# Written-out orders of work for each engine, and one PSUM bank for each narrow gate, in a graph network with LSTM windows

## The chip, the cores and the metric

One core of one Trainium2 chip runs the whole program. The metric is device time in microseconds (us) of one launch: 622.24 us, the median of three runs (621.96 to 626.3).

## The reference

The input is `x`, 32 graphs of 256 nodes with 128 features, and one weighted adjacency matrix. Two blocks follow each other, each with a residual sum and a normalisation over the features:

```python
x = layernorm(x + L0(x, adj))
x = layernorm(x + L1(x))
# L0: two graph layers, then LSTMs over windows of 1, 2, 3, 4 nodes
h = relu(adj @ (x @ Wg0 + bg0)); h = relu(adj @ (h @ Wg1 + bg1))
for p in 1..4:                       # windows of p nodes, in place
    last = lstm_last(Wih[p-1], Whh[p-1], windows of h)   # gates i, f, g, o
    h[:, every p-th node] = last
# L1: attention over 256 edges (src, dst), 4 heads
Xq, Xv = x @ W_lin.T, x @ W_val.T
e = a . leaky_relu(Xq[src] + Xq[dst]) + log(adj[src, dst])
attn = softmax of e over the edges with the same src
Y = segment_sum(attn * Xv[dst], src); out = Y @ W_out.T
```

Products that feed the LSTMs are split into a high and a low part (`_hi`, `_lo`), so one product is three matmuls: high x high, high x low and low x high.

## The kernel before

**Groups and pairs.** The 32 graphs are 16 pairs; pairs 0 to 7 are group 0, 8 to 15 group 1. The work of a pair is cut into pieces, named by short words, and each piece has a part on several engines: TensorE (PE), VectorE (DVE), ScalarE (ACT), GpSimd (POOL) and the SyncE queue (SP). Semaphores tie the parts together; each engine takes its own parts strictly one after the other.

**Pieces.** Graph layers of a pair: `x` (split the input), `z` (adjacency product), `h1`, `u`, `h2` (the hidden state, written to `hT_hi`, `hT_lo`). The recurrence: 44 steps for both groups, each a step of one of ten jobs (`JOBS`); a step of a job with windows of 1 to 3 nodes works on two halves (8 columns times 64, two PSUM banks for each gate), one with windows of 4 nodes (`4a`, `4b`) on a single half. A step computes the gates I and G (`first_gates`), F (`forget_gate`) and O (`last_gate`) on PE and ACT, and `candidate`, `cell_part`, `state` on DVE. Edges of a pair: `t` (`turned`, transpose of the state), `y` (residual sum and normalisation), `xh` (high and low part of the result, POOL makes the low one), `gv` (`gathered`, edge ends by a matmul), `q` (`queries`), `v` (`values_of`), `s` (`scores_of`). Softmax of a group over its edges: a chain of DVE scans with two PE transposes (`turn_scores`, `turn_weights`) and one exponential on ACT. Rows of a pair: `vs` (`scaled`, POOL), `ym` (`summed`), `op` (`projected`), then `za`, `zbs`, ... (residual sum and second normalisation) and the store.

**Order.** `make_plan` writes one list of pieces, `PLAN`, and every engine walks the same list (`walk`, line 497), taking the pieces in which it has a part. The list has four stretches: graph layers of group 0, staggered by one pair from layer to layer; the recurrence of group 0 with the graph layers of group 1 spread evenly between its gates; the recurrence of group 1 with the edges, the softmax and the first two rows (`EARLY_ROWS = 2`) of group 0 spread in the same way; and at the end the edges of group 1, staggered by pair, with rows 2 to 7 at six of its rounds and inside the softmax of group 1, and then rows 8 to 15.

**Gates and banks.** Gates have banks 0 to 3 of the eight PSUM banks. Gate number `G`, counted over all steps, takes banks 2*(G % 2) and the next one, whether it needs one or two, and its first matmul waits until ACT has read gate G-2:

```python
        def gate_sum(n, g, kind, low):
            ...
            if kind == 0 and not low:
                ge(pe, gate_sb, G - 1)
```

In `first_gates` (line 1193) the matmuls of I and G alternate: I high, G high, I low, G low, and the same again for the recurrent part. On ACT, `last_gate` (line 722) is the O gate followed by the wait for the cell and its tanh.

**Banks 4 to 7** serve the other pieces: `h2` of group 0 has bank 6 alone, `t` of group 1 alternates between 4 and 7, `q` and `s` of group 1 share bank 2 (so `queries(k)` waits for the scores of k-1).

Of the kernel before, what the change touches and what calls it, by code (L numbers as in the profile page):

```python
# [12 lines left out]
P = 128  # L13
# [25 lines left out]
def lstm_steps(HB):  # L39
# [4 lines left out]
    steps, gates, full = [], 0, 0  # L44
    for n, (grp, job, s) in enumerate(order):
# [5 lines left out]
        st["gate"] = {g: gates + k for k, g in enumerate(names)}  # L51
        gates += len(names)
# [18 lines left out]


def spread(groups, slots):

    at = {s: [] for s in slots}
    for i, g in enumerate(groups):
        at[slots[i * len(slots) // len(groups)]] += g
    return at


def make_plan(STEPS, NK, HK, early_rows):

    plan = []


    for i in range(HK + 4):
        if i < 4:  # L90
            plan.append(("x", i))
        if i < HK:
            plan.append(("z", i))
        for name, lag in (("h1", 1), ("u", 2), ("h2", 3)):
            if 0 <= i - lag < HK:
                plan.append((name, i - lag))
        if i == HK + 1:
            plan.append(("z", HK))
        if i == HK + 2:
            plan.append(("h1", HK))  # L100
        if 0 <= i - 1 < HK or i == HK + 2:
            plan.append(("zs", i - 1 if i - 1 < HK else HK))
        if 4 <= i < HK + 2:
            plan.append(("x", i))
        if 2 <= i < 9:
            plan.append(("wl", i - 2))
        if i == 9:
            plan.append(("keys", 0))
        if 0 <= i - 2 < HK:
            plan += [("h1s", i - 2), ("h1r", i - 2)]  # L110
        if 0 <= i - 3 < HK:
            plan += [("us", i - 3), ("uh", i - 3)]
        if 0 <= i - 4 < HK:
            plan.append(("h2s", i - 4))
    plan += [("h1s", HK), ("su", 0)]


    layers = [[("h1r", HK), ("z", HK + 1), ("zs", HK + 1), ("x", HK + 2)], [("u", HK), ("us", HK)]]
    for k in range(HK + 1, NK + 1):
        a, b, c = [("uh", k - 1)], [], [("h2", k - 1), ("h2s", k - 1)]  # L120
        if k < NK:
            a += [("h1", k), ("h1s", k)]
            b += [("h1r", k)]
            c += [("u", k), ("us", k)]
        if k + 2 < NK:
            a.append(("x", k + 2))
        if k + 1 < NK:
            b += [("z", k + 1), ("zs", k + 1)]
        layers += [a, b, c]
    for i in range(1, 6):  # L130
        layers[i - 1] = [("su", i)] + layers[i - 1]


    graph = []
    for k in range(HK):
        graph.append([("t", k), ("y", k), ("bs", k), ("ba", k)])
    graph[4].append(("pw", 0))
    graph[5].append(("sh4", 0))
    graph[6] += [("ap", 0)]
    graph[7] += [("xh", 0), ("ap", 1)]  # L140
    graph.append([("pw", 1), ("gv", 0), ("gs", 0)])
    graph.append([("q", 0), ("lr", 0), ("xh", 1), ("sh4", 1)])
    graph.append([("v", 0), ("vc", 0), ("ap", 2)])
    for k in range(1, HK):
        graph.append([("gv", k), ("s", k - 1), ("gs", k), ("e", k - 1)])
        graph.append([("q", k), ("lr", k)] + ([("xh", k + 1)] if k + 1 < HK else []))
        graph.append([("v", k), ("vc", k)] + ([("ap", k + 2)] if k + 2 < HK else []))
    graph.append([("s", HK - 1), ("e", HK - 1), ("ln", 0), ("lg", 0), ("st", 0)])
    graph += [[("m0", 0)], [("m1", 0), ("ex", 0)], [("d0", 0)], [("d1", 0)], [("w", 0), ("wt", 0)], [("at", 0), ("vs", 0)]]
    for k in range(early_rows):  # L150
        graph.append([("vs", k + 1), ("ym", k), ("yc", k)])
        graph.append([("op", k), ("za", k), ("zbs", k), ("zba", k), ("zpw", k)])
        if k:
            graph[-2] += [("zsh", k - 1)]
            graph[-1] += [("zap", k - 1)]


    turn = next(n for n, st in enumerate(STEPS) if st["grp"] == 1)
    done = max(n for n, st in enumerate(STEPS) if st["grp"] == 0)

    def slots(a, b):
        return [(n, part) for n in range(a, b) if STEPS[n]["p"] > 1
                for part in (("ig", "f", "o") if STEPS[n]["s"] else ("o",))]

    at = spread(layers, slots(0, turn))
    at.update(spread(graph, slots(done + 1, len(STEPS))))
    for n, st in enumerate(STEPS):
        for part in (("ig", "f", "o") if st["s"] else ("ig", "o")):
            plan.append((part, n))
            plan += at.get((n, part), [])  # L170


    if early_rows:
        plan += [("zsh", early_rows - 1), ("zap", early_rows - 1)]
    row = [early_rows]

    def rows_part(lag):

        k = row[0]
        row[0] += 1  # L180
        parts = []
        if k < HK:
            if k + 1 < HK:
                parts.append(("vs", k + 1))
            parts += [("ym", k), ("yc", k)]
        if early_rows <= k - 1 < HK:
            parts += [("op", k - 1), ("za", k - 1), ("zbs", k - 1), ("zba", k - 1), ("zsq", k - 1)]
        if early_rows <= k - 2 < HK:
            parts += [("zrc", k - 2), ("zsh", k - 2), ("zap", k - 2)]
        return parts  # L190

    for r in range(HK + 5):
        k = HK + r

        def on(lag):
            return HK <= k - lag < NK
        if on(0):
            plan.append(("t", k))
        if on(2):
            plan.append(("gv", k - 2))  # L200
        if on(4):
            plan.append(("s", k - 4))
        if on(3):
            plan += [("q", k - 3), ("v", k - 3)]
        if on(0):
            plan += [("y", k), ("bs", k), ("ba", k), ("sq", k)]
        if on(2):
            plan.append(("gs", k - 2))
        if on(4):
            plan.append(("e", k - 4))  # L210
        if on(3):
            plan += [("lr", k - 3), ("vc", k - 3)]
        if on(1):
            plan += [("rc", k - 1), ("sh", k - 1), ("ap", k - 1), ("xh", k - 1)]
        if r in (0, 1, 2, 9, 10, 11):
            plan += rows_part(r)
    plan += [("lg", 1), ("st", 1)]
    softmax = [[("m0", 1)], [("m1", 1), ("ex", 1)], [("d0", 1)], [("d1", 1)], [("w", 1), ("wt", 1)]]
    for part in softmax:
        plan += part  # L220
        if row[0] < HK + 2:
            plan += rows_part(0)
    plan += [("at", 1), ("vs", HK)]
    while row[0] < HK + 2:
        plan += rows_part(0)


    for i in range(HK + 6):
        k = HK + i

        def on(lag):
            return HK <= k - lag < NK
        if on(-1):
            plan.append(("vs", k + 1))
        if on(0):
            plan.append(("ym", k))
        if on(2):
            plan.append(("op", k - 2))
        if on(1):
            plan.append(("yc", k - 1))  # L240
        if on(3):
            plan.append(("za", k - 3))
        if on(4):
            plan.append(("zrc", k - 4))
        if on(3):
            plan.append(("zbs", k - 3))
        if on(4):
            plan.append(("zsh", k - 4))
        if on(3):
            plan.append(("zba", k - 3))  # L250
        if on(5):
            plan.append(("zap", k - 5))
        if on(3):
            plan.append(("zsq", k - 3))
    return plan


def build(nc, x, adjT, adj, layers, WihT, WhhT, bih, bhh, linear, heads, src, ends, out):
# [21 lines left out]
    EARLY_ROWS = 2  # L280
    PLAN = make_plan(STEPS, NK, HK, EARLY_ROWS)
# [32 lines left out]
    stat = [sb("all", f"stat{i}", [P, TJ, 6]) for i in range(2)]  # L314
    mv = [sb("all", f"mv{g}", [P, HK, TJ, 2]) for g in range(NG)]
# [122 lines left out]
    def bank_s(k):  # L438
        return bank_q(k)[:, 0:2 * NH * ET].rearrange("p (j c) -> p j c", j=ET)
# [57 lines left out]
    def walk(parts):  # L497

        for name, k in PLAN:
            if name in parts:  # L500
                parts[name](k)
# [12 lines left out]
    GRAPH_ORDER = 2 * ET  # L514
# [860 lines left out]
```

## Time and profile before

| | |
|---|---|
| median of three runs | 622.24 us |
| the profiled execution | 621.93 us, of which the span from first to last instruction is 620.0 us |
| PE | busy 513.1 us (83%) in 2596 matmuls, mean granted clock 0.916 |
| DVE | busy 382.7 us (62%) |
| ACT | busy 320.7 us (52%) |
| POOL | busy 90.7 us (15%) |
| DMA | 15.93 MB, 26 GB/s on average |
| chain that ended last | PE 63%, ACT 14%, DVE 14%, issue 4%, POOL 3% |

A granted clock of 1.00 is 2.4 GHz and 0.50 is 1.2 GHz; a value between says how much of a stretch had the higher one. A row of a timeline shows its start, its duration, the engine, the line and what is written from what; in brackets stands how long the engine was idle just before, and what it waited for.

### The profile page before, as it was taken

To read this page: it belongs to the slowest core of one execution; us is meant where nothing else is said; L and a number is where in the kernel's file an instruction comes from. 1 tells how busy PE (TensorE), PEld (TensorE's weight loads), DVE (VectorE), ACT (ScalarE), POOL (GpSimd) and SP (SyncE) were. 2 spreads that over 40 slices of the span, in tenths; PEclk is the share of its full clock that TensorE was granted. 3 is DMA by queue.
4 is the path that set the end of the run, shared out by engine and by line. 5 is a ranking of instruction groups with operands and counts; after the bars stand their busy time and mean duration, and the time that the engine had idled before them with its cause. 6 is when DMAs were issued, how large, how long until landed. Compare 5 with 4: busy or idle time off the path is not lost.

```text
span 620.0 us, 7196 instructions
## 1 busy us (share of the span) xinstructions
PE 513.1 (83%) x2596; PEld 436.5 (70%) x2596; DVE 382.7 (62%) x791; ACT 320.7 (52%) x500; POOL 90.7 (15%) x90
## 2 busy tenths in 40 slices
PE   6986887889999998889999999985779868577194
PEld 6875566769998675568789988763668757466183
DVE  2883675887787666677877665646487432204646
ACT  4662762646565555653556656645245332324347
POOL 4671000000000000000131111100132010010140
PEclk9997998999999999999999999989788776858598
DMA  5520000000000000011110000000011100000103
GB/s 158 166 69 1 2 17 1 17 18 2 17 22 13 1 1 0 1 33 29 41 35 2 1 1 1 0 1 1 1 52 35 51 17 0 1 0 35 51 10 126
DMA packets 9219, 15.93 MB, mean 26 GB/s; under 512 B 1505, under 2 KB 1889, under 8 KB 9185
## 3 DMA queue, kind: packets, MB, share of 16 engines
q1 hardware_dynamic: 9184, 15.49, 8.1%
q8 instruction: 20, 0.33, 0.2%
q14 instruction: 15, 0.11, 0.1%
HBM read 11.29 MB, written 4.19 MB: 25 GB/s over the span
## 4 chain that ended last, share of the span: by engine, by line
PE 63%; ACT 14%; DVE 14%; issue 4%; POOL 3%; DMA 1%; ACTq 0%; SPq 0%; DVEq 0%
PE ps L1091 62%; ACT gate_a L709 5%; ACT gate_c L709 2%; POOL x_lo L645 1%; DVE stat L1056 1%; ACT x L737 1%; DMA wl_raw<-in_WhhT 1%; DVE both_lo L988 1%; DVE x L1048 1%; DVE gate_a L923 1%; ACT x_hi L749 1%; ACT both_hi L755 1%; POOL x_lo L600 1%; ACT gate_c L731 1%; DVE hT_lo L837 1%
## 5 line engine op out<-in xcount | busy, mean ns | idle before, releaser
L1091 PE MATMUL ps<-hT_hi,wl_hi 128*128 128x512 f32 (+2 forms) x252 | 87.6, 410 | 30.0 <-ACT gate_a L709 23.4
L709 ACT ACTIVATE gate_a<-ps,bias_gate 128x512 f32<-128x512 f32 (+3 forms) x68 | 58.2, 856 | 90.1 <-PE ps L1091 87.9
L1091 PEld LDWEIGHTS ps<-hT_hi,wl_hi 128*128 128x128 f32 x252 | 43.6, 192 | 54.3 <-ACT gate_a L709 38.9
L1091 PE MATMUL ps<-hT_hi,wl_lo 128*128 128x512 f32 (+2 forms) x252 | 79.7, 378 | 0.0
L1091 PE MATMUL ps<-hT_lo,wl_hi 128*128 128x512 f32 (+2 forms) x252 | 72.5, 378 | 0.0
L709 ACT ACTIVATE gate_c<-ps,bias_gate 128x1024 f32<-128x1024 f32 (+3 forms) x44 | 38.9, 884 | 52.6 <-PE ps L1091 52.6
L1091 PEld LDWEIGHTS ps<-hT_lo,wl_hi 128*128 128x128 f32 x252 | 46.4, 191 | 8.6 <-DVE hT_lo L942 0.4
L1091 PEld LDWEIGHTS ps<-hT_hi,wl_lo 128*128 128x128 f32 x252 | 46.9, 191 | 6.2
L645 POOL TENSOR_TENSOR x_lo<-x,x_hi 128x512 fp32r<-128x512 f32 x16 | 23.1, 1444 | 157.0 <-ACT x_hi L749 157.0
L1091 PE MATMUL ps<-h_rec_hi,wl_hi 128*128 128x512 f32 (+2 forms) x144 | 44.9, 366 | 0.0
L1091 PE MATMUL ps<-h_rec_hi,wl_lo 128*128 128x512 f32 (+2 forms) x144 | 44.7, 364 | 0.0
L600 POOL TENSOR_TENSOR x_lo<-xs,x_hi 128x512 fp32r<-128x512 f32 x16 | 21.2, 1326 | 139.4 <-ACT x_hi L679 139.4
L1091 PE MATMUL ps<-h_rec_lo,wl_hi 128*128 128x512 f32 (+2 forms) x144 | 40.6, 363 | 0.0
L1091 PE MATMUL ps<-scatter,vs 128*128 128x256 f32 x128 | 36.4, 439 | 4.2 <-POOL vs L655 3.3
L1091 PE MATMUL ps<-gather,x_hi 128*128 128x512 f32 x64 | 25.8, 491 | 16.1 <-POOL x_lo L645 16.1
L709 ACT ACTIVATE gate_b<-ps,bias_gate 128x1024 f32<-128x1024 f32 (+3 forms) x44 | 38.6, 876 | 0.0
L910 DVE TENSOR_TENSOR gate_c<-gate_c,cell 128x512 f32<-128x512 f32 (+3 forms) x24 | 20.6, 860 | 25.8 <-ACT gate_c L709 25.8
L923 DVE TENSOR_TENSOR gate_a<-gate_a,gate_c 128x512 f32<-128x512 f32 (+3 forms) x24 | 20.2, 840 | 26.3 <-ACT gate_c L731 26.3
L923 DVE TENSOR_TENSOR gate_c<-gate_c,gate_a 128x1024 f32<-128x1024 f32 (+3 forms) x20 | 21.0, 1049 | 24.7 <-ACT gate_a L731 24.7
L988 DVE TENSOR_TENSOR both_lo<-ps,both_hi 128x512 fp32r<-128x512 f32 x16 | 11.0, 690 | 39.1 <-ACT both_hi L755 39.1
L1091 PEld LDWEIGHTS ps<-scatter,vs 128*128 128x128 f32 x128 | 27.6, 224 | 9.4 <-POOL vs L655 4.0
L900 DVE TENSOR_TENSOR gate_b<-gate_a,gate_b 128x512 f32<-128x512 f32 (+3 forms) x24 | 20.2, 841 | 22.0 <-ACT gate_b L709 21.7
(177 smaller groups left out, 1148.7 us busy)
## 6 DMA issues: line engine op xcount, KB each, us to landing
xs<-in_x SPq DMA_DIRECT2D x32, 256.0 KB, 2.6
out<-x SPq DMA_DIRECT2D x16, 256.0 KB, 2.0
wl_raw<-in_WihT SPq DMA_DIRECT2D x2, 256.0 KB, 3.3
wl_raw<-in_WihT SPq DMA_DIRECT2D x1, 512.0 KB, 4.4
wl_raw<-in_WhhT SPq DMA_DIRECT2D x1, 512.0 KB, 5.7
adjT_raw<-in_adjT SPq DMA_DIRECT2D x1, 256.0 KB, 2.8
wl_raw<-in_WhhT SPq DMA_DIRECT2D x1, 256.0 KB, 3.9
adj_raw<-in_adj SPq DMA_DIRECT2D x1, 256.0 KB, 2.7
```

Of the source, the lines that this page charges most:

```text
L600: nc.gpsimd.tensor_tensor(x_lo[k % 2][:, :, :, :], xs[k % 2][:, :, :, :], x_hi[k % 2][:, :, :, :].bitcast(F32), ALU.subtract).then_inc(x_s ...
L645: nc.gpsimd.tensor_tensor(x1_lo[k % 2][:, :, :], pair(x1, k), x1_hi[k % 2][:, :, :].bitcast(F32), ALU.subtract).then_inc(x1_split, 1)
L709: nc.scalar.activation(tile[n % 2][:, 0:st["cols"]].rearrange("p (h c) -> p h c", h=k), ps[:, b:b + k, 0:st["sub"]], GATE_FUNC[g], bias=bi ...
L731: nc.scalar.activation(to[:, cols], c[:, cols], ACT.Tanh).then_inc(tanh_ready, 1)
L737: last = nc.scalar.activation(pair(x1, k)[:, g, :], pair(x1, k)[:, g, :], ACT.Identity, bias=pair(shift, k)[:, g:g + 1], scale=pair(rstd, ...
L749: nc.scalar.copy(x1_hi[k % 2][:, :, :], pair(x1, k)).then_inc(x1_high, 1)
L755: nc.scalar.copy(both_hi[k % 2][:, :, :], bank_gv(k)[:, :, 0:E]).then_inc(both_high, 1)
L900: nc.vector.tensor_tensor(gate_b[par][:, cols], gate_a[par][:, cols], gate_b[par][:, cols], ALU.mult).then_inc(in_gate, 1)
L910: nc.vector.tensor_tensor(gate_c[par][:, cols], gate_c[par][:, cols], c, ALU.mult).then_inc(keep_gate, 1)
L923: nc.vector.tensor_tensor(h[:, cols], go[par][:, cols], th[par][:, cols], ALU.mult).then_inc(h_ready, 1)
L988: nc.vector.tensor_tensor(both_lo[k % 2][:, :, :], bank_gv(k)[:, :, 0:E], both_hi[k % 2][:, :, :].bitcast(F32), ALU.subtract).then_inc(bot ...
L1091: return nc.tensor.matmul(out_, lhsT, rhs, start=start, stop=stop, skip_group_check=True)
```

## The change

Three things change. **The order:** `make_plan`, `spread` and `walk` go. Each engine has a list of calls of its own, written out, so that the orders of two engines need no longer agree. `EARLY_ROWS` goes too: all sixteen rows run after the recurrence, with the square root on ACT for each of them (POOL made it for the first two), and `z_stats` has tiles of its own (`zstat`). On SP all reloads of `x` stand ahead of all stores. **Gates and banks:** a gate takes as many banks as it has halves, round the four banks; a step of `4a` or `4b` so takes one bank for each gate, and a gate waits for the last reader of its own banks (`free`). In `first_gates` the recurrent matmuls of I come ahead of those of G, and in a first step (no recurrent part) all of I comes ahead of G. **Other waits:** ACT's tanh of the cell is a piece of its own (`cell_tanh`), as is the copy of the gathered sums; `h2` of group 0 has two banks; `t` of group 1 has one bank instead of two; the scores of group 1 have bank 7, so `queries` of group 1 waits for the leaky part of the pair before instead of its scores.

```diff
+        width = len(subs)
+        for g in names:
+            bank = (bank + width - 1) // width * width % 4
+            st["gate"][g], st["bank"][g] = gates, bank
+            st["free"][g] = max(user[bank:bank + width])
+            gates += 1
+            user[bank:bank + width] = [gates] * width
+            bank += width
...
     def bank_h2(k):
-        return ps[:, 6 if k < HK else 7, :]
+        return ps[:, 6 + k % 2 if k < HK else 7, :]
     def bank_t(k):
-        return ps[:, 6 + k % 2 if k < HK else (4, 7)[k % 2], :]
+        return ps[:, 6 + k % 2 if k < HK else 4, :]
...
             if kind == 0 and not low:
-                ge(pe, gate_sb, G - 1)
+                ge(pe, gate_sb, st["free"][g])
...
             gate_sum(n, GATE_I, 0, False)
-            gate_sum(n, GATE_G, 0, False)
+            if st["s"]:
+                gate_sum(n, GATE_G, 0, False)
...
             gate_sum(n, GATE_I, 0, True)
+            if not st["s"]:
+                gate_sum(n, GATE_G, 0, False)
             gate_sum(n, GATE_G, 0, True)
...
                 gate_sum(n, GATE_I, 1, False)
-                gate_sum(n, GATE_G, 1, False)
                 pe.wait_ge(h_split, st["need_h"])
                 gate_sum(n, GATE_I, 1, True)
+                gate_sum(n, GATE_G, 1, False)
                 gate_sum(n, GATE_G, 1, True)
...
         def queries(k):
             pe.wait_ge(both_split, k + 1)
-            ge(pe, e_ready, k)
+            ge(pe, lr_ready, k)
+            if k < HK:
+                ge(pe, e_ready, k)
...
PE, end of the graph layers of group 0:
+        u_product(5); h2_product(4); h1_product(7); u_product(6); h2_product(5); u_product(7); z_product(8); h2_product(6)
+        h2_product(7); h1_product(8); z_product(9); first_gates(0); last_gate(0); set_up(2); first_gates(1); set_up(3)
...
PE, end of the recurrence, and the edges of group 1:
+        turn_scores(0); first_gates(41); forget_gate(41); last_gate(41); first_gates(42); forget_gate(42); last_gate(42)
+        first_gates(43); forget_gate(43); last_gate(43); turn_weights(0); values_of(6); values_of(7); turned(8); turned(9)
+        summed(0); turned(10); summed(1); projected(0); turned(11); summed(2); turned(12); gathered(8); summed(3)
+        values_of(8); turned(13); projected(1); gathered(9); projected(2); turned(14); queries(8); gathered(10); turned(15)
+        values_of(9); queries(9); summed(4); scores_of(8); values_of(10); gathered(11); scores_of(9); queries(10)
+        values_of(11); gathered(12); projected(3); queries(11); scores_of(10); gathered(13); queries(12); summed(5)
+        scores_of(11); values_of(12); queries(13); gathered(14); projected(4); scores_of(12); values_of(13); queries(14)
+        gathered(15); scores_of(13); scores_of(14); queries(15); values_of(14); scores_of(15); turn_scores(1); projected(5)
+        summed(6); values_of(15); projected(6); summed(7); turn_weights(1); projected(7); summed(8); summed(9); projected(8)
...
ACT, the same stretch:
+        values_out(7); summed(0); deviation(8); deviation(9); summed(1); normal(8); x1_high_part(8); deviation(10)
+        summed(2); normal(9); gathered(8); deviation(11); gathered_sums(8); x1_high_part(9); normal(10); x1_high_part(10)
+        gathered(9); gathered_sums(9); deviation(12); summed(3); queries(8); values_out(8); gathered(10); normal(11)
...
DVE, the same stretch:
+        y_sum(8); y_stats(8); y_sum(9); y_moments(8); y_stats(9); y_sum(10); y_moments(9); y_inverse(8); y_shift(8)
+        y_inverse(9); y_stats(10); normal(8); y_sum(11); z_sum(0); y_shift(9); y_moments(10); y_stats(11); y_moments(11)
+        z_stats(0); y_inverse(10); normal(9); y_sum(12); y_shift(10); gathered(8); y_stats(12); normal(10); z_sum(1)
...
```

## Rows read from the trace of the kernel before

**Rows 1.** Windows by stage: us; busy PE, PEld, DVE, ACT, POOL; clock; DMA share; GB/s.
```profile
0.00:58.80 58.80, 44.85 (x299) 41.27 (x299) 33.05 (x46) 30.11 (x47) 32.50 (x44) 0.94 0.35 103
58.80:300.00 241.20, 215.81 (x1079) 176.99 (x1078) 174.21 (x252) 134.22 (x165) 11.53 (x8) 0.99 0.04 12
300.00:400.00 100.00, 96.07 (x535) 85.35 (x534) 69.53 (x126) 62.29 (x101) 16.22 (x10) 1.00 0.04 11
400.00:453.90 53.90, 41.34 (x179) 32.34 (x179) 28.83 (x55) 23.58 (x36) 4.56 (x4) 0.91 0.00 1
453.90:573.00 119.10, 89.91 (x372) 78.31 (x371) 50.53 (x200) 45.22 (x95) 17.58 (x17) 0.74 0.08 25
573.00:587.50 14.50, 1.78 (x12) 1.40 (x12) 9.42 (x25) 6.59 (x15) 1.09 (x2) 0.54 0.15 55
587.50:620.00 32.50, 23.32 (x128) 20.83 (x128) 17.16 (x92) 18.70 (x45) 7.25 (x7) 0.87 0.17 65
```

**Rows 2.** Waits of PE, whole span: us in total, times, longest.
```profile
PE ps L1300 <- DVE weight L1036: 16.2, 2, 10.9
PE ps L1091 <- POOL x_lo L645: 16.1, 7, 3.7
PE ps L1091 <- DVE hT_lo L837: 8.0, 4, 4.8
PE ps L1091 <- DVE scores L999: 7.0, 7, 1.7
PE ps L1091 <- DVE adjT_lo L802: 5.1, 1, 5.1
...
PE ps L1091 <- issue: 2.6, 1, 2.6
```

**Rows 3.** Waits of PE from 58.8 to 400 us.
```profile
PE ps L1091 <- ACT gate_a L709: 21.1, 28, 2.1
PE ps L1091 <- DVE ends_row L862: 3.2, 1, 3.2
PE ps L1091 <- ACT gate_c L709: 3.0, 8, 0.7
```

**Rows 4.** Timeline of PE: O gate of a step with windows of one node.
```profile
62.72 0.73 PE L1091 MATMUL ps<-hT_hi,wl_hi 128*128 128x512 f32 x2 [0.80 <-ACT gate_a L709]
```

**Rows 5.** Timeline at the end of the recurrence.
```profile
435.91 0.47 PE L1300 MATMUL ps<-ident,weight 64*128 64x64 f32 x2 [5.24 <-DVE weight L1036]
...
439.27 0.69 ACT L709 ACTIVATE gate_c<-ps,bias_gate 128x512 f32<-128x512 f32 x1 [7.47 <-PE ps L1091]
```

**Rows 6.** Timeline: one round of the edges of group 1.
```profile
498.96 1.04 PE L1091 MATMUL ps<-gather,x_hi 128*128 128x512 f32 x2 [1.86 <-POOL x_lo L645]
...
504.62 0.47 PE L1091 MATMUL ps<-both_hi,lin_hi 128*128 128x512 f32 x1 [1.19 <-DVE scores L999]
...
510.17 1.22 PE L1091 MATMUL ps<-gather,x_hi 128*128 128x512 f32 x2 [1.81 <-POOL x_lo L645]
```

**Rows 7.** Timeline of PE at clock 1.00: sixteen transposes, a gather, scores, a row.
```profile
268.84 0.22 PE L1091 MATMUL ps<-ident_r,hT_hi 128*128 128x128 f32 x1
...
272.20 0.68 PE L1091 MATMUL ps<-hT_hi,wl_hi 128*128 128x512 f32 x2
...
401.49 0.62 PE L1091 MATMUL ps<-gather,x_hi 128*128 128x512 f32 x2
...
403.36 0.95 PE L1091 MATMUL ps<-head_raw,lr 128*128 128x4 f32 x8
404.17 0.47 PE L1091 MATMUL ps<-hT_hi,wl_hi 128*128 128x512 f32 x1
...
594.68 1.05 PE L1091 MATMUL ps<-lin_raw,yt 128*128 128x128 f32 x8
595.57 1.89 PE L1091 MATMUL ps<-scatter,vs 128*128 128x256 f32 x8
597.30 1.05 PE L1091 MATMUL ps<-lin_raw,yt 128*128 128x128 f32 x8
```

More of the change, by code:

```diff
@@ L44, in lstm_steps @@
     steps, gates, full = [], 0, 0
+    bank, user = 0, [0] * 4
     for n, (grp, job, s) in enumerate(order):
@@ L50, in lstm_steps @@
         names = (GATE_I, GATE_G, GATE_F, GATE_O) if s else (GATE_I, GATE_G, GATE_O)
-        st["gate"] = {g: gates + k for k, g in enumerate(names)}
-        gates += len(names)
+        st["gate"], st["bank"], st["free"] = {}, {}, {}
+        width = len(subs)
[6 more added lines that the diff above has]
+            bank += width
         full += s > 0
@@ L70, in lstm_steps @@
     return steps, gates
[L73 to L255, printed above, removed]
@@ L314, in build @@
     stat = [sb("all", f"stat{i}", [P, TJ, 6]) for i in range(2)]
+    zstat = [sb("all", f"zstat{i}", [P, TJ, 6]) for i in range(2)]
     mv = [sb("all", f"mv{g}", [P, HK, TJ, 2]) for g in range(NG)]
@@ new lines, in _ @@
+        gathered_sums(13); queries(12); deviation(15); deviation_last(1); gathered(13); x1_high_part(14); result(0)
+        normal(15); values_out(12); queries(13); gathered(14); gathered_sums(14); x1_high_part(15); deviation_last(2)
+        queries(14); deviation_last(3); values_out(13); gathered(15); gathered_sums(15); summed(5); queries(15); result(1)
+        result(2); values_out(14); exponentials(1); summed(6); result(3); summed(7); deviation_last(4); values_out(15)
+        result(4); deviation_last(5); summed(8); deviation_last(6); summed(9); result(5); deviation_last(7); result(6)
@@ L796, in _ @@
+        summed(10); result(7); deviation_last(8); summed(11); deviation_last(9); result(8); summed(12); deviation_last(10)
+        result(9); summed(13); deviation_last(11); result(10); deviation_last(12); summed(14); result(11)
+        deviation_last(13); summed(15); result(12); result(13); deviation_last(14); deviation_last(15); result(14)
+        result(15)
     @block.vector
@@ new lines, in _ @@
+        gathered(4); cell_part(36); scores_out(3); state(36); leaky(4); candidate(37); gathered(5); scores_out(4)
+        cell_part(37); state(37); normal(7); leaky(5); candidate(38); gathered(6); scores_out(5); leaky(6); candidate(39)
+        state(38); scores_out(6); gathered(7); cell_part(39); leaky(7); state(39); scores_out(7); add_logs(0); candidate(40)
+        cell_part(40); maxima(0); shifted(0); state(40); candidate(41); cell_part(41); running_sums(0); state(41)
+        candidate(42); cell_part(42); sums(0); state(42); weights(0); candidate(43); cell_part(43); attn_of(0); state(43)
@@ L1318, in projected @@
             last.then_inc(o_ps, 1)
-        walk({"z": z_product, "h1": h1_product, "u": u_product, "h2": h2_product, "su": set_up, "ig": first_gates,
-              "f": forget_gate, "o": last_gate, "t": turned, "gv": gathered, "q": queries, "v": values_of, "s": scores_of,
-              "st": turn_scores, "wt": turn_weights, "ym": summed, "op": projected})
+        z_product(0); z_product(1); h1_product(0); z_product(2); u_product(0); h1_product(1); z_product(3); h1_product(2)
+        z_product(4); h2_product(0); u_product(1); h1_product(3); z_product(5); u_product(2); h1_product(4); h2_product(1)
@@ L1324, in build @@
+        summed(10); projected(9); summed(11); projected(10); summed(12); projected(11); summed(13); projected(12)
+        summed(14); projected(13); summed(15); projected(14); projected(15)
     stacks["all"].close()
```

194 lines of the change are left out of this document (152 added, 42 removed).

## Prediction

> **What bounds the kernel now.** I read four views: busy time and granted clock by stage, the waits of PE, the chain of waits, and the timeline where the first three point. The stages [rows 1] are the graph layers of group 0 (A, to 58.8 us), the two recurrences with other work between their gates (B, to 400), the end of the second recurrence (C, to 453.9), the edges of group 1 (D, to 573), the softmax of group 1 (E, to 587.5) and rows 8 to 15 (F, to 620). PE is the engine to watch in all of them: in the stretch from 300 to 400 us it is busy 96.07 of 100 us at clock 1.00, and nothing but less PE work could shorten that. The others are not so full. PE's idle time, stage length minus busy time, is 14.0 us in A, 29.3 in B (25.4 to 300, 3.9 after), 12.6 in C, 29.2 in D, 12.7 in E and 9.2 in F; and where it idles most its clock falls too: 0.74 in D. There PE was busy 89.91 us, but at full clock the same work would have taken about 89.91 x 0.74 = 67 us.
>
> So the question is which waits an order of its own takes from PE, and what is late next.
>
> In D the wait is a ring. From one gather to the next are 510.17 - 498.96 = 11.2 us [rows 6]. The queries wait for the scores of the pair before; behind the queries ACT and DVE copy and make the leaky part; only then, in the common list, come normalisation, high part and POOL's low part, and the next gather waits for that. PE lost 16.1 us on that low part in 7 waits and 7.0 us on the scores in 7 [rows 2]: 23.1 of the 29.2.
>
> **A, the first layers.** PE waits 8.0 us for the low part of the state, 4.8 us of it in one piece ahead of the last product [rows 2]: with one bank, `h2(k)` waits until DVE has read pair k-1. With two banks and `u(7)`, `z(8)`, `z(9)` placed around the last products this goes. The 5.1 us before the first matmul stay [rows 2]. At 0.94 the clock costs 44.85 x 0.06 = 2.7 us, so 8.0 + 2.7 = 10.7 us can be had; `z(9)`, twelve matmuls of 256 columns (half of the 512 whose price is in D: 12 x 0.117 = 1.4 us), moves in. DVE is next: 33.05 us of work in some 51, enough room. I take -8; ends -3 (the waits only change their name) and -10.
>
> **B, the recurrences.** Idle 29.3 us, of which three rows are 27.3: 21.1 for ACT's reading of gate I, 3.0 for that of the other gates, 3.2 for DVE's copy inside the set-up [rows 3]. A wait for gate I is 21.1 / 28 = 0.75 us in the mean, 0.80 us in the row ahead of an O gate, which wants gate I's banks [rows 3, 4]. Before, two matmuls (G low) stood between the end of I and that wait; now six. Four matmuls more are 4 x 0.234 = 0.94 us (0.234 = 1.87 us for the eight of a gather [rows 7]), more than the wait. In recurrent steps it is the same count before F; with one half it is two matmuls, 0.47 us, but there the two spare banks take over. The set-up wait gets the gates of step 1 in front of it. I take back 16 of 21.1, 2 of 3.0 and 3.2, plus the 1.4 us of `z(9)`: 22.6. What I add: some 68 pieces of other work are now placed by an order that need not fit the chip. Before, all waits other than the three rows were 2.0 us; I allow 4.6 us more. Sum -18; ends -8 (ACT or DVE, each in series with PE from step to step, becomes the limit instead) and -26. DVE is busy 243.7 of 341.2 us and would be at 75%.
>
> **C, the end of the recurrence.** Idle 12.6 us. PE stands 5.24 us at the transpose of the softmax weights, and the gates behind it in the list stand too; ACT, which they feed, idles 7.47 us [rows 5]. The new list puts that transpose behind the last gate. At 0.91 the clock costs 41.34 x 0.09 = 3.7 us. Rows 0 and 1 leave for D: 2 x (1.73 + 0.89) = 5.2 us [rows 7]. That is 21.5 us at most. Against it: step 43 needs step 42's state, the two are neighbours, and nothing else is left to fill that gap, and the softmax operations of DVE remain between the cells. I keep 7.5 us for this: -14; ends -6 and -19.
>
> **D, the edges of group 1.** Prices at clock 1.00 [rows 7]: sixteen transposes 272.20 - 268.84 = 3.36, so 1.68 for each pair; gather 403.36 - 401.49 = 1.87; queries, three matmuls of 512 columns, 0.70; scores 404.17 - 403.36 = 0.81, values (eight small matmuls too) 0.81; a row 0.89 + 1.73. Eight pairs are 8 x 5.87 = 47.0; the two values left from group 0 1.6; six `summed` and five `projected`, which the new list has ahead of the transpose of the scores, 10.4 + 4.4. Sum 63.4 us of PE work. The head, while DVE ends the last state, is about 3 us as before (2.6 us of wait in the rows [rows 2]). Does the ring go? The new ACT list has the high part of pairs 9 and 10 ahead of the copy of the queries of pair 8, and the queries no longer wait for scores: the gather of pair k+1 hangs on nothing of pair k but the bank, whose readers (two copies, one subtraction) are done about 2 us after it (the first query matmul starts 504.62 - 498.96 = 5.7 us after the gather's [rows 6], less twice 1.87 for the gather at half the clock), while PE has 4 us of other pieces. DVE (50.5 us) and ACT (45.2) have room in 83 us, two more rows with them. One new bond: `t` has one bank, so `turned(k+1)` waits for the sum of pair k on DVE; the list puts 2 to 5 us of other pieces between. I allow 13.6 us of waits and 3 us until the clock is up: 63.4 + 3 + 13.6 + 3 = 83, -36. Ends: -15 (the ring returns in another form, 9.5 us a round) and -46.
>
> Here a rule speaks against the change. First the rows: at 0.895 busy (58.8 to 300) PE kept 0.99, with waits of up to 2.1 us; at 0.75 busy (D) it fell to 0.74 [rows 1, 3]. I take it that D, nearer to 0.8 and with shorter waits, keeps the upper level. The Trainium skill, "TensorE: Matmul & The Clock Gate", section "A second HAM failure mode: psum-queue depth-cycling", says that a kernel that goes round its PSUM banks idles briefly between groups of matmuls so often that the clock swings between its two levels. By that rule the clock would stay where it was; this is a rival below.
>
> **E and F.** The chain of DVE between the two transposes of the scores lasts as long; rows 5 to 7 now fill PE inside, but the end is set by the chain (10.9 us of wait for the weights [rows 2]): 0, ends -2 and +2. Rows 8 to 15 cost PE 8 x 2.62 = 21 of 32.5 us as before, but what DVE and ACT still owe of rows 4 to 7 falls into F: +2, ends -1 and +6.
>
> **At nothing.** SP's stores stand behind all reloads; the last reload waits for the sum of pair 14, and ACT's first result stands behind the square root of pair 15, so that cover is whole; without it a store would be late by one round. POOL loses two powers, ACT gains two square roots of four columns.
>
> **Sum.** -8 - 18 - 14 - 36 + 0 + 2 = -74. The profiled execution took 621.93 us (its span and 1.9 around it), 0.3 under the median: 621.9 - 74 = 548 us. The ends hardly fall together; the forecast's own range is 532 to 566.
>
> **Rivals.**
> - *The clock stays down in D* (the rule above). D becomes 63.4 / 0.74 + 3 + 13.6 = 102 us, -17 instead of -36: 567 us. For it: D has the most changes of bank. Against it: the row from 58.8 to 300. 0.12.
> - *A second ring in D*, through the single bank of `t` and DVE's list, which has square roots of ACT ahead of the next sum. A round of 9.5 us instead of 11.2 saves 13: 621.9 - 8 - 18 - 14 - 13 + 2 = 571 us. Against it: the pieces between. 0.10.
> - *PE all but full*: -9 - 24 - 17 - 46 + 0 = -96, 526 us. For it: from 300 to 400 it was 96% busy with such a mixture. 0.10.
> - *Slower: other work stops the gates.* In B and C some 28 pieces of layers and 40 of edges stand in PE's list between gates; one that is late holds every gate behind it, and the recurrence has no slack. From 1.1 us for each of 68 pieces the 74 us are used up; at 1.3 us it is 621.9 - 74 + 88 = 636 us. For it: two orders that no longer agree can do this at any piece. Against it: 2.0 us of such waits in B before, with the same pieces. 0.06.
> - *The lists bring no other order where it counts*, ACT limits the gates and the ring returns unchanged: about 618 us. 0.04.
>
> **Numbers.** The forecast has 0.58. From 528 to 584 us lie the forecast, the rival of the clock, most of the second ring and a third of the full PE: 0.82. Under 1% (6 us) a measurement of this kernel cannot be told from no change: faster 0.90, same 0.04, slower 0.06.
>
> **What would show it.** Right: PE's wait for the low part falls from 16.1 to under 4 us and that for gate I from 21.1 to under 7; the first gate matmul comes at about 51 us; one of the two waits for the softmax weights is gone; from the last gate to the transpose of the scores of group 1 about 83 us at a clock over 0.9. Wrong: a new first row in PE's waits of over 15 us (the second ring, or gates behind late pieces), or 0.74 again in D.

## The result

The changed kernel takes **500.04 us** in the median of four runs (498.23 to 503.4), the kernel before 622.1 us beside it: ratio 0.803 [0.797, 0.810], 122 us less. Forecast were 74 us less, 548 us, with a range from 528 to 584: the sign and the four larger places (A to D) were right, the size was not, and the two last stages fell where 0 and +2 us were forecast.

The page after, busy time and its share of the span, and from the 40 slices the rows of PE and of the granted clock:

```profile
span 496.7 us, 7182 instructions
PE 472.9 (95%) x2596; PEld 412.1 (83%) x2596; DVE 369.0 (74%) x789; ACT 321.6 (65%) x507; POOL 88.4 (18%) x86
PE   5999999999999999999999999998997899998894
PEclk9999999999999999999999999999998899999998
```

The two kernels' mean granted clocks give the shortest account: busy time times granted clock is the time that the work would take at full clock. Before, PE was busy 513.1 us at 0.916: 470 us of work at full clock. Now it is 472.9 at 0.990: 468 us. The work has stayed. What went is PE's idle time (620.0 - 513.1 = 106.9 before, 496.7 - 472.9 = 23.8 now, so 83 us) and the time that the lower clock cost (43 before, 5 now, so 38 us); together 121 of the 123.3 us by which the profiled spans differ.

By stage, cut at marks that both kernels have: the first gate matmul, the transpose of the scores of group 0, the last gate matmul, the transposes of scores and of weights of group 1, and the first scatter after them. In the kernel after:

```profile
0.00:48.18 48.18, 42.54 (x312) 39.85 (x313) 32.68 (x48) 30.75 (x48) 34.43 (x44) 1.00 0.43 132
48.18:365.25 317.07, 314.40 (x1655) 270.50 (x1654) 241.04 (x387) 206.22 (x276) 27.19 (x18) 1.00 0.04 12
365.25:386.65 21.40, 18.87 (x75) 14.54 (x73) 17.59 (x29) 13.12 (x19) 0.00 (x0) 0.92 0.00 0
386.65:457.43 70.78, 67.45 (x379) 60.76 (x378) 46.40 (x189) 40.18 (x88) 18.39 (x16) 0.98 0.09 27
457.43:468.04 10.61, 8.13 (x53) 7.02 (x53) 9.61 (x24) 8.56 (x17) 1.10 (x2) 1.00 0.21 75
468.04:496.70 28.66, 21.49 (x128) 19.46 (x128) 21.72 (x117) 22.79 (x61) 7.25 (x7) 0.94 0.29 111
```

The rows of the kernel before that answer to the second, third and fourth of these (its [rows 1], and with them the forecast, end B at 400 us, so B and C are best read together: 32 us less were forecast, 55.8 measured):

```profile
58.88:414.42 355.54, 324.30 (x1676) 272.68 (x1675) 251.91 (x389) 204.80 (x278) 27.75 (x18) 0.99 0.04 11
414.42:453.27 38.85, 28.21 (x107) 21.34 (x108) 20.59 (x39) 14.91 (x21) 3.93 (x4) 0.88 0.00 1
453.27:573.03 119.76, 90.54 (x377) 78.94 (x376) 50.53 (x200) 45.62 (x95) 18.21 (x17) 0.74 0.08 25
```

| stage | before, us | after, us | change | forecast (ends) |
|---|---|---|---|---|
| A | 58.9 | 48.2 | -10.7 | -8 (-3, -10) |
| B, to the transpose of the scores | 355.5 | 317.1 | -38.4 | -18 (-8, -26) |
| C, from there to the last gate | 38.8 | 21.4 | -17.4 | -14 (-6, -19) |
| D | 119.8 | 70.8 | -49.0 | -36 (-15, -46) |
| E | 14.5 | 10.6 | -3.9 | 0 (-2, +2) |
| F | 32.5 | 28.7 | -3.8 | +2 (-1, +6) |

PE's waits in the whole span. Before, beside [rows 2]:

```profile
PE ps L1091 <- ACT gate_a L709: 23.4, 30, 2.1
```

After:

```profile
PE ps L1021 <- DVE adjT_lo L686: 4.9, 1, 4.9
PE ps L1021 <- DVE h_rec_hi L822: 3.2, 2, 2.5
PE ps L1021 <- ACT gate_a L534: 1.5, 1, 1.5
PE ps L1239 <- DVE weight L921: 1.4, 1, 1.4
```

The first was forecast to stay. Of the 23.4 us for gate I in 30 waits one of 1.5 is left. The low part of the edges (16.1 in 7) has no row in the stretch of D at all.

### The profile page after: what moved, and what is told of

The parts are those of the page before. It is cut to its first block, busy times and chain, and to the rows that moved or that the text cites. A ratio compares the mean times of both kernels' runs of the same rounds, so it can differ in the third digit from the quotient of the medians.

```text
span 496.7 us, 7182 instructions
## 1 busy us (share of the span) xinstructions
PE 472.9 (95%) x2596; PEld 412.1 (83%) x2596; DVE 369.0 (74%) x789; ACT 321.6 (65%) x507; POOL 88.4 (18%) x86
## 4 chain that ended last, share of the span: by engine, by line
PE 86%; ACT 5%; DVE 4%; DMA 2%; issue 1%; POOL 1%; ACTq 0%; SPq 0%; DVEq 0%; POOLq 0%
PE ps L1021 86%; DMA xs<-in_x 2%; POOL x_lo L419 1%; DVE gate_a L807 1%; ACT gate_c L534 1%; ACT gate_a L534 0%; ACT x_hi L504 0%; DVE u_lo L714 0%; ACT gate_c L559 0%; DVE zstat L939 0%; DVE cell L798 0%; DVE x L933 0%; DVE gate_c L795 0%; DVE h_rec_hi L822 0%; ACT L613 0%
## 5 line engine op out<-in xcount | busy, mean ns | idle before, releaser
L1021 PE MATMUL ps<-hT_hi,wl_hi 128*128 128x512 f32 (+2 forms) x252 | 82.9, 391 | 2.0 <-ACT gate_a L534 1.5
L1021 PE MATMUL ps<-hT_lo,wl_hi 128*128 128x512 f32 (+2 forms) x252 | 74.8, 374 | 0.0
L1021 PE MATMUL ps<-h_rec_lo,wl_hi 128*128 128x512 f32 (+2 forms) x144 | 44.7, 365 | 0.0
L419 POOL TENSOR_TENSOR x_lo<-xs,x_hi 128x512 fp32r<-128x512 f32 x16 | 23.1, 1445 | 102.2 <-ACT x_hi L504 102.0
L464 POOL TENSOR_TENSOR x_lo<-x,x_hi 128x512 fp32r<-128x512 f32 x16 | 21.5, 1346 | 100.7 <-ACT x_hi L577 100.7
L1021 PEld LDWEIGHTS ps<-h_rec_hi,wl_hi 128*128 128x128 f32 x144 | 26.4, 190 | 7.9 <-issue 4.0
L1021 PE MATMUL ps<-scatter,vs 128*128 128x256 f32 x128 | 31.7, 394 | 0.6 <-POOL vs L474 0.6
L785 DVE TENSOR_TENSOR gate_b<-gate_a,gate_b 128x512 f32<-128x512 f32 (+3 forms) x24 | 21.2, 882 | 13.5 <-ACT gate_b L534 13.5
L1021 PEld LDWEIGHTS ps<-h_rec_lo,wl_hi 128*128 128x128 f32 x144 | 26.3, 190 | 3.9 <-DVE h_rec_lo L826 0.5
L474 POOL TENSOR_TENSOR vs<-values,attn 128x512 f32<-128x512 f32 x16 | 16.7, 1051 | 71.9 <-ACT values L596 58.3
L1021 PEld LDWEIGHTS ps<-h_rec_hi,wl_lo 128*128 128x128 f32 x144 | 26.4, 190 | 3.7
```

Source lines behind the costliest of these rows:

```text
L419: nc.gpsimd.tensor_tensor(x_lo[k % 2][:, :, :, :], xs[k % 2][:, :, :, :], x_hi[k % 2][:, :, :, :].bitcast(F32), ALU.subtract).then_inc(x_s ...
L464: nc.gpsimd.tensor_tensor(x1_lo[k % 2][:, :, :], pair(x1, k), x1_hi[k % 2][:, :, :].bitcast(F32), ALU.subtract).then_inc(x1_split, 1)
L474: nc.gpsimd.tensor_tensor(vs[k % 2][:, :, :].rearrange("p g (h d) -> p (g h) d", h=NH), values[g][:, kk].rearrange("p g (h d) -> p (g h) d ...
L785: nc.vector.tensor_tensor(gate_b[par][:, cols], gate_a[par][:, cols], gate_b[par][:, cols], ALU.mult).then_inc(in_gate, 1)
L1021: return nc.tensor.matmul(out_, lhsT, rhs, start=start, stop=stop, skip_group_check=True)
```

## The experiments

Twelve kernels ran. The theory: the forecast's places are right, and each wait goes almost wholly. The rivals: one part carries all of it, or the clock does. "Before" beside each is the same kernel on the same chip: 621.3 us for the first four, 622.8 for the next four, 622.3 for the last four.

**1. The gate part alone, and the changed kernel without it.**

```diff
-        st["gate"] = {g: gates + k for k, g in enumerate(names)}
...
+            bank = (bank + width - 1) // width * width % 4
+            st["gate"][g], st["bank"][g] = gates, bank
...
-            gate_sum(n, GATE_G, 0, False)
+            if st["s"]:
+                gate_sum(n, GATE_G, 0, False)
...
```

> The kernel before, in its common order, with the gate part of the change alone: banks by width and I ahead of G. If PE's waits for the readers of the gates are a loss of their own (24 us of idle time in B, and about 0.2 us more for each of the 36 waits because the stream of matmuls has to fill again): 590 to 602 us, and PE's waits for gate_a and gate_c under 8 us together. If the orders of the engines are what counts and the gate part only moves the waits to ACT or DVE: 612 to 622 us.

Measured: 601.77 us, ratio 0.969 [0.962, 0.976], **-19.5 us**. The time is in the range of the first case; its sign is not quite, for PE still waits 10.3 + 0.5 us for the two gates in B, not under 8.

The same lines the other way, with the lists of the change kept:

> The changed kernel without the gate part: its own orders, but every gate takes a pair of banks in turn and I and G alternate as before. If the waits for the readers of the gates are a loss of their own: 515 to 530 us, with 15 us or more of PE waiting for gate_a and gate_c. If free orders cover those waits with other work: 500 to 506 us.

Measured: 543.35 us, ratio 0.877 [0.868, 0.886]: **+43 us** on the changed kernel, beyond the ranges of both cases. So the gate part is worth twice as much under the lists of the change. Waits of PE in B, first with the gate part alone, then with the lists alone:

```profile
PE ps L1099 <- ACT gate_a L717: 10.3, 13, 2.2
PE ps L1099 <- DVE ends_row L870: 3.0, 1, 3.0
PE ps L1099 <- DVE hT_hi L946: 2.0, 2, 1.2
```

```profile
PE ps L1013 <- ACT gate_a L526: 24.6, 32, 4.6
PE ps L1013 <- ACT gate_c L526: 3.3, 6, 1.1
```

The banks and the order of the matmuls take 28 waits to 13; the lists alone leave them at 32; both together leave one.

**2. The common order under everything else.** The changed kernel, with `make_plan` and `walk` put back, and the banks and waits of the change kept. The first two rows stay behind the recurrence; ACT's tanh stands directly behind its O gate again:

```diff
...
-        z_product(0); z_product(1); h1_product(0); z_product(2); u_product(0); h1_product(1); ...
+    def walk(parts):
+        for name, k in PLAN:
+            if name in parts:
+                parts[name](k)
...
```

> The changed kernel with all its banks, waits, gate order and split pieces, but every engine again walks the one common list of before (with the first two rows after the recurrence, like all others). If the written orders are the larger part (ring of the edges, weights' transpose in front of gates, drained layers): 575 to 605 us. If the banks and waits are the larger part: 510 to 545 us.

Measured: 589.74 us, ratio 0.950 [0.944, 0.956]. The low part of the edges is waited for again, 16.9 us in 8 waits, and D takes 105.6 us: the banks alone don't break the ring, the order does. The window of D:

```profile
431.50:537.10 105.60, 80.69 (x370) 71.11 (x369) 48.59 (x188) 43.78 (x91) 18.77 (x16) 0.82 0.08 23
```

**3. One line of the common order moved: the ring of D.** In the rounds of group 1 in the list of the kernel before, normalisation and high part of a pair (k-1) go ahead of the copies and the leaky part of the pairs in front of it (k-2 to k-4):

```diff
+        if on(1):
+            plan += [("rc", k - 1), ("sh", k - 1), ("ap", k - 1), ("xh", k - 1)]
         if on(2):
             plan.append(("gs", k - 2))
...
-        if on(1):
-            plan += [("rc", k - 1), ("sh", k - 1), ("ap", k - 1), ("xh", k - 1)]
```

> The kernel before with one line of its list moved: in the rounds of the edges of group 1 the normalisation and the high part of pair k-1 stand ahead of the leaky part and the values of pair k-3. If the ring through the common list is what holds a round at 11.2 us: PE's wait for the low part falls from 16 to under 4 us, a round to 7.5 to 8.5 us, the granted clock of the stage rises, 590 to 602 us. If the scores' wait and the banks hold it: the wait moves to the scores, 615 to 622 us.

Measured: 603.33 us, ratio 0.971 [0.964, 0.979], just above the range of the first case. D falls from 119.8 to 99.6 us. The wait for the low part is gone from PE's rows in D, and the next one behind it grew from 7.0 us [rows 2], so a round still takes up to 9.7 us (gathers at 496.82 and 506.48), not 7.5 to 8.5:

```profile
PE ps L1091 <- DVE scores L999: 11.5, 7, 3.1
```

The changed kernel's banks for `q`, `s` and `t` of group 1 added to that, so that the queries no longer wait for scores:

```diff
-        return ps[:, 6 + k % 2 if k < HK else (4, 7)[k % 2], :]
+        return ps[:, 6 + k % 2 if k < HK else 4, :]
...
-        return bank_q(k)[:, 0:2 * NH * ET].rearrange("p (j c) -> p j c", j=ET)
+        return (bank_q(k) if k < HK else ps[:, 7, :])[:, 0:2 * NH * ET].rearrange("p (j c) -> p j c", j=ET)
...
-            ge(pe, e_ready, k)
+            ge(pe, lr_ready, k)
+            if k < HK:
+                ge(pe, e_ready, k)
...
```

> The kernel before with the moved normalisation (as in b_ring) and with the banks and waits of the change in the edges of group 1: scores in bank 7, queries wait for the leaky part, one bank for the transposes. If the scores' wait of 11.5 us, into which the ring's wait turned in part, is a loss of its own: 588 to 596 us. If it only passes to the next wait of the common order: 600 to 606 us, as b_ring.

Measured: 588.54 us, ratio 0.945 [0.943, 0.948], and D is 81.2 us. The windows of D, first with the line moved, then with the banks too:

```profile
457.30:556.90 99.60, 79.89 (x378) 71.04 (x376) 50.03 (x200) 44.84 (x95) 18.30 (x17) 0.83 0.09 30
```

```profile
458.51:539.75 81.24, 72.03 (x378) 64.36 (x376) 49.79 (x200) 44.07 (x95) 18.33 (x17) 0.92 0.12 36
```

The clock in D goes with the waits: 0.74, 0.83, 0.92, and 0.98 in the changed kernel, at idle times of 29.2, 19.7, 9.2 and 3.3 us (stage length less PE's busy time), while the work stays the same (66 to 67 us at full clock). The sum of the idle time alone doesn't set it: in experiment 2, D has 24.9 us of it and a clock of 0.82. One line and three banks, without any list of its own, bring 38.6 of D's 49 us.

**4. The two halves of the gate part under the lists of the change.** Without the banks:

```diff
...
-                ge(pe, gate_sb, st["free"][g])
+                ge(pe, gate_sb, G - 1)
...
```

> The changed kernel with the banks of before (every gate takes a pair in turn); I ahead of G stays. The steps with two halves take the same pairs as with the new rule, so only the 4a and 4b steps can lose. If most of the 43 us that the gate part was worth lies in the single banks of those steps: 520 to 535 us. If it lies in I ahead of G: 502 to 512 us.

Without I ahead of G:

```diff
-            if st["s"]:
-                gate_sum(n, GATE_G, 0, False)
+            gate_sum(n, GATE_G, 0, False)
...
```

> The changed kernel with I and G alternating as before; the banks by width stay. If I ahead of G carries most of the 43 us: 520 to 540 us, with PE's waits for gate_a over 15 us. If the single banks carry it: 500 to 510 us.

Measured: 519.39 us, ratio 0.832 [0.827, 0.837], and 517.97 us, 0.832 [0.828, 0.837]. Neither half carries most of the 43 us: both times lie just under the ranges for that. Each is worth 18 to 19 us on the changed kernel when it is taken out last, and 24 to 25 when it is put in first (from 543.35).

**5. The tanh on ACT.** In 23 of 44 steps the changed kernel's ACT has other pieces between a step's O gate and its tanh, in 12 of them gates of the next step. Here the tanh follows at once, as before, in all steps but step 7:

```diff
...
-        first_gates(1); last_gate(1); first_gates(2); cell_tanh(1); last_gate(2); cell_tanh(2); first_gates(3); last_gate(3)
+        first_gates(1); last_gate(1); cell_tanh(1); first_gates(2); last_gate(2); cell_tanh(2); first_gates(3); last_gate(3); cell_tanh(3)
...
```

> The changed kernel with ACT's tanh of the cell put back directly behind the O gate for every step but step 7 (it moves some twenty of the 44). If ACT, standing at the tanh until DVE has the cell, is what left 10 us of gate waits in the common order: 506 to 520 us. If the order of the tanh does not matter: 498 to 502 us.

Measured: 506.77 us, ratio 0.815 [0.811, 0.818]: **+6.7 us**, and the waits for gate I are 4.9 us in 7 instead of 1.5 in 1.

**6. All parts in the common order.** Gate part, moved line and the three banks together, on the kernel before (edits as in 1 and 3):

> The kernel before, in its common order, with all three parts taken alone so far: the gate part, the line of normalisation moved ahead of the queries, and the banks of q, s and t of the edges. Alone the first gave -19.5 us (601.77 against 621.32) and the other two -34.3 us (588.54 against 622.79). Theory, the parts work in different stages and one common order can hold them: 622 - 19.5 - 34.3 = 568 us (565 to 573), and what is left to the changed kernel's 500 us, about 68, is what orders of each engine's own bring beside that. Rival 1, in the common order ACT or DVE takes over as the limit once PE's waits go: 575 to 590 us. Rival 2, the parts need one another, as gate part and own orders did (taken out of the changed kernel the gate part cost 43 us, twice what it gave alone): under 563 us. Stage from the last gate to the transpose of the scores of group 1: 74 to 84 us by the theory (81.2 in the kernel with the edges alone).

Measured: 569.97 us, ratio 0.916 [0.911, 0.921], against 568 by adding up. So the parts neither help nor hinder one another in one common order, and what the changed kernel has on top is 570 - 500 = **70 us**. By stage, from this kernel to the changed one: A -13.4, B -22.7, C -18.5, D -10.2, E -3.9, F -4.1. The 70 us are not the lists alone: this kernel also lacks the second bank of `h2` (in A) and has the first two rows in C, 5.2 us of PE's work that the change moves behind it. This kernel with these two added was not run. What the common order keeps is seen in the timelines of PE and ACT at one of its 13 waits:

```profile
75.00 0.73 PE L1099 MATMUL ps<-hT_hi,wl_hi 128*128 128x512 f32 x2 [1.01 <-ACT gate_a L717]
```

```profile
72.89 1.06 ACT L739 ACTIVATE gate_a<-gate_b 128x1024 f32<-128x1024 f32 x1 [0.61 <-DVE gate_b L911]
73.85 1.10 ACT L717 ACTIVATE gate_a<-ps,bias_gate 128x1024 f32<-128x1024 f32 x1
```

That ACT's place decides is seen there: it stands 0.61 us at the tanh until DVE has the cell, then takes 1.06 us for it, and only then reads the next step's gate I, for whose bank PE waits. While O gate and tanh are one piece, the tanh has no other place. Experiment 5 puts it back there in the changed kernel, and six more waits for gate I appear.

**7. The halves of the gate part in the common order** (edits as in 4, on the kernel before):

> The kernel before with one half of the gate part: only the order of the gate matmuls (gate I's product ahead of G's), banks as they were. Together the halves gave -19.5 us in the common order. Theory, the halves add up as they nearly did under own orders (24 and 25 us each there): -8 to -12, 610 to 614 us. Rival 1, with two banks of two the order alone only moves the wait from one gate to the next: 617 to 624 us, and the wait for gate I stays above 15 us. Rival 2, the order carries all of it: 600 to 605 us.

> The kernel before with the other half of the gate part: one bank for each gate where a step has one half, order of the matmuls as it was. Only the steps with one half (the second recurrence's, group 1 steps) have other banks, so by the theory that the halves add up: 610 to 614 us, with the wait for gate I smaller in those steps alone. Rival 1, the banks carry nearly all: 601 to 606 us. Rival 2, in the common order other work stands between the gates anyway and the banks bring little: 617 to 624 us.

Measured: 614.38 us, ratio 0.985 [0.977, 0.992], and 612.63 us, 0.985 [0.981, 0.990]: -7.9 and -9.6, sum -17.5 against -19.5 for both. The intervals leave 5 to 14 us for the one and 6 to 12 for the other, so they add up as far as can be told, and neither carries all. PE's wait for gate I in the whole span falls from 23.4 us in 30 waits to 13.8 in 16 with the order alone and to 15.7 in 20 with the banks alone. (The steps that get other banks are those with one half, `4a` and `4b`, of both recurrences; the expectation names only the second.)

**8. One piece moved back in PE's list.**

```diff
-        first_gates(43); forget_gate(43); last_gate(43); turn_weights(0); values_of(6); values_of(7); turned(8); turned(9)
+        turn_weights(0); first_gates(43); forget_gate(43); last_gate(43); values_of(6); values_of(7); turned(8); turned(9)
```

> The changed kernel with one piece moved back in PE's list: the transpose of group 0's softmax weights stands ahead of the gates of step 43 again, as the kernel before had it, not behind its last gate. In the kernel before PE stood 5.24 us there. Theory, the wait for the weights there was a loss of its own, so PE waits at that place again: +2.5 to +5 us, 502.5 to 505 us, and the wait appears at the transpose. Rival, in the changed kernel PE stands 2.5 us between the gates of steps 42 and 43 anyway and the weights are ready by then: the transpose fills that hole, 498 to 501 us, and the move itself was worth nothing.

Measured: 511.17 us, ratio 0.821 [0.816, 0.825] against 0.803 [0.797, 0.810]: **+11 us**, where the two intervals leave 6 to 16. That is above the theory's upper end, and the rival is out. Timeline of PE, first of the changed kernel at that place, then with the piece moved back:

```profile
380.94 0.77 PE L1021 MATMUL ps<-h_rec_hi,wl_hi 128*128 128x512 f32 x1 [2.53 <-DVE h_rec_hi L822]
381.50 0.63 PE L1021 MATMUL ps<-h_rec_hi,wl_lo 128*128 128x512 f32 x1
381.93 0.63 PE L1021 MATMUL ps<-h_rec_lo,wl_hi 128*128 128x512 f32 x1
...
384.27 0.41 PE L1021 MATMUL ps<-hT_lo,wl_hi 128*128 128x512 f32 x1
384.51 0.40 PE L1021 MATMUL ps<-h_rec_hi,wl_hi 128*128 128x512 f32 x1
```

```profile
384.65 0.47 PE L1239 MATMUL ps<-ident,weight 64*128 64x64 f32 x2 [6.71 <-DVE weight L921]
```

And the windows behind it with the piece moved back:

```profile
384.65:389.91 5.26, 5.26 (x15) 4.13 (x16) 0.00 (x0) 0.56 (x1) 0.00 (x0) 0.55 0.00 0
389.91:392.75 2.84, 2.84 (x14) 2.27 (x13) 1.20 (x2) 1.51 (x3) 0.00 (x0) 1.00 0.00 0
392.75:399.20 6.45, 4.12 (x25) 3.66 (x23) 3.75 (x9) 2.38 (x4) 2.05 (x2) 1.00 0.01 3
399.20:409.70 10.50, 10.50 (x33) 9.07 (x34) 5.25 (x27) 2.47 (x4) 1.05 (x1) 0.52 0.27 76
```

The first two of D in the changed kernel:

```profile
386.65:393.10 6.45, 4.58 (x28) 3.97 (x27) 3.76 (x9) 2.40 (x4) 2.06 (x2) 1.00 0.01 3
393.10:398.33 5.23, 5.23 (x19) 4.67 (x19) 2.58 (x13) 0.09 (x1) 0.04 (x1) 0.67 0.34 102
```

The wait is 6.71 - 2.53 = 4.2 us longer; the profiled span is 505.9 - 496.7 = 9.2 us longer. By stage, C is 5.1 us longer (26.5 against 21.4), D 2.3, A 0.9 and F 0.8; A ends before the moved piece. Behind a wait the next matmuls start 0.43 us apart, not 0.24: in the changed kernel's rows above 381.50 to 381.93 against 384.27 to 384.51. With the piece moved back the clock is 0.55 there for 5.26 us. But it is at 1.00 again from 389.91 to 399.20 us. The fall in D is a second one, behind the short idle stretches at D's head; the changed kernel has it at the same place, only shorter. What the experiment shows of the price is C: 4.2 us of idle time and some 1 us of slow matmuls behind it. That the longer fall in D comes of the moved piece is not shown.

## Why the prediction was wrong in size

**The step that failed** is the allowance, in every stage, for waits that the lists would leave or bring: "I allow 4.6 us more" in B, "I keep 7.5 us" in C, "13.6 us of waits and 3 us until the clock is up" in D, and the 0 and +2 of E and F. At full clock the work of PE could be read off the page (513.1 x 0.916 = 470 us). The forecast, less the 1.9 us around the span, left 76 us of idle time and low clock on top of it; 29 were left (496.7 - 468). "PE all but full" stood among the rivals with 0.10 and was the case, and even its sum of -96 was too small, since it was added from ends that held allowances too.

- **B, 20 of the 49 us that were missing.** PE's idle time fell from 31.2 to 2.7 us, by 28.5 where I took back 16.6 (21.2 less 4.6). Late foreign pieces, the rival that ended slower, cost nothing: PE's waits in B are 1.5 us for gate I, 0.6 for the state and 0.2 for the other gates, and no piece of other work is among them. (The 2.0 us of the kernel before that I set against this rival were waits for the state, not for such pieces.) The mechanism was in part another too: six matmuls in place of two cover ACT's read of gate I (experiments 1, 4 and 7), but only if ACT is free to read it, which its own list sees to (experiments 5 and 6). The two act on the same waits, and the gate part was worth 19.5 us put in first and 43 us put in last. The moved work was 3.0 us, not 1.4: `z(9)` to A, and the values of pairs 6 and 7, 0.81 us each, to D. That leaves 6.9 us of busy time; the clock, 0.99 to 1.00 on 324 us, is about 3.2 of it. The other 3.7 us can be placed by an estimate: the first matmuls behind a wait last longer. In the kernel before, one such group starts at 62.72 us [rows 4], and these two follow:

```profile
63.29 0.63 PE L1091 MATMUL ps<-hT_hi,wl_lo 128*128 128x512 f32 x2
63.76 0.63 PE L1091 MATMUL ps<-hT_lo,wl_hi 128*128 128x512 f32 x2
```

  The one behind the wait takes 0.57 us to the next start, the one after it 0.47. With this 0.1 us for each of the 39 waits of B before and the 3 after, it is 3.6 us (the expectation of experiment 1 had put 0.2 us on each).
- **D, 13 us.** The work was priced well: 67.45 us busy at 0.98 is 66.1 us, the forecast had 63.4. Idle time, head and all, is 3.3 us, where 16.6 stood in the sum; the clock cost 1.4 us, not 3. That the ring goes, and why, is shown by experiment 3: list order first, the bank of `q` and `s` next. The bond through the single bank of `t`, the second ring, shows once, as a wait for the sum of pair 8:

```profile
393.10 0.43 PE L1021 MATMUL ps<-ident_r,hT_hi 128*128 128x128 f32 x1 [0.78 <-DVE x L832]
```

- **The clock as a rival.** It followed the waits up to 0.98. The changed kernel goes round its banks for 496.7 us at a mean clock of 0.990. The Trainium skill, "TensorE: Matmul & The Clock Gate", section "A second HAM failure mode: psum-queue depth-cycling", tells of a kernel that goes round its banks and idles so often between groups of matmuls that the clock swings between its two levels; here going round the banks alone did not do that. By that section the throughput falls by what each drop and rise of the clock between bursts costs; in that the trace agrees, with matmuls 0.43 us apart in place of 0.24 behind a wait of 2.53 us (experiment 8).
- **C, 3.4 us.** 4.0 us are left of the 7.5 kept: the hole of 2.53 us between steps 42 and 43, and 18.87 x 0.08 = 1.5 us of clock behind it. The transposed weights I priced at the 5.24 us of their wait; moved back into the changed kernel they make C 5.1 us longer, close to that price, and the launch 11 (6 to 16). What the rest is stays open (experiment 8).
- **A, 2.7 us.** The wait for the low part of the state went, and the clock is 1.00; the first gate matmul came at 48.18 us where I said 51.
- **E, 3.9 us.** I wrote that DVE's chain lasts as long. It doesn't, since the common list was in its way on two engines. On DVE, sum and statistics of a row stood between the scans and their maximum; after, the chain runs through. Timeline of DVE, before and after:

```profile
574.26 0.68 DVE L1018 TENSOR_TENSOR_SCAN run_b<-pen,ps 64x256 f32<-64x256 f32 x1
574.97 0.69 DVE L1048 TENSOR_TENSOR x<-ps,x 128x512 f32<-128x512 f32 x1
...
577.16 0.41 DVE L1021 TENSOR_TENSOR top<-run_f,run_b 64x256 f32<-64x256 f32 x1
577.61 0.42 DVE L1022 TENSOR_TENSOR top<-ps,top 64x256 f32<-64x256 f32 x1
...
580.68 0.68 DVE L1027 TENSOR_TENSOR_SCAN run_f<-same,ex 64x256 f32<-64x256 f32 x1 [2.25 <-ACT ex L772]
```

```profile
458.66 0.68 DVE L903 TENSOR_TENSOR_SCAN run_b<-pen,ps 64x256 f32<-64x256 f32 x1
459.37 0.42 DVE L906 TENSOR_TENSOR top<-run_f,run_b 64x256 f32<-64x256 f32 x1
...
460.88 0.67 DVE L912 TENSOR_TENSOR_SCAN run_f<-same,ex 64x256 f32<-64x256 f32 x1
```

  Some 2.2 us of row work are out of DVE's chain. The wait of 2.25 us for the exponential was ACT's: before, a result of a row and the load of the activation table stood ahead of it, while its input was ready at 577.61 + 0.42 = 578.0 us. After, the same load starts before the maximum is taken. Timeline of ACT, before and after:

```profile
577.28 1.65 ACT L786 ACTIVATE x<-x,shift,rstd 128x128 f32<-128x128 f32 x4
578.94 1.28 ACT L772 ACT_TABLE_LOAD   x1
580.24 0.42 ACT L772 ACTIVATE ex<-top 64x256 f32<-64x256 f32 x1
```

```profile
458.58 1.28 ACT L604 ACT_TABLE_LOAD   x1
460.27 0.42 ACT L604 ACTIVATE ex<-top 64x256 f32<-64x256 f32 x1 [0.41 <-DVE top L907]
```

- **F, 5.8 us.** Nothing was owed from E. PE's busy time fell from 23.32 to 21.49 us with the clock (0.87 to 0.94), its idle time from 9.2 to 7.2.

What stays open: which engine's list brings how much of the 70 us, and how much of it is the second bank of `h2` and the two moved rows, was not taken apart. The terms A, E and F rest on the timelines, not on experiments of their own.

## What to carry to other kernels

Where an engine's work at full clock (busy time times granted clock) is far below the span, and its waits have names that an edit takes away one by one, sum up from that work and put an allowance only where a named row stands behind it. Price a wait of PE at its idle time and the slow stretch just behind it (here 4.2 and some 1 us), and look at where the clock falls again before more is put down to it. Two edits that shorten the same wait, one by more cover and one by an earlier release, are not two terms of a sum: ask what each leaves when it is alone.

## What the runs showed of the hardware

One idle stretch of 6.71 us in an otherwise full PE was followed by 5.26 us at a granted clock of 0.55, and then by 1.00; one of 2.53 us already put the next five matmuls 0.43 us apart. In the kernel before, idle stretches of 1.2 to 1.9 us in the round of [rows 6] went with a clock of 0.74 in D. Without the wait for the low part, while that for the scores grew to 11.5 us, it was 0.83; without both it was 0.92. A group of matmuls behind a wait took 0.1 us longer to the next start than one in the stream (0.57 against 0.47 us at full clock).
